# Two-layer GNN on one core: index lists requested one pair ahead, ten counted and six gathered tiles a pair, counts of four tiles made in the first layer

**Profile.** How to read it: one execution, slowest core, us unless ns; L and a number is a source line. 1 busy time by engine, 2 the same in 40 slices (tenths; PEclk the granted TensorE clock), 3 DMA queues, 4 the chain that set the end, 5 groups by cost and what they waited for, 6 DMA issues and landing times.

```text
span 3282.3 us, 80682 instructions
## 1 busy us (share of the span) xinstructions
PE 2522.7 (77%) x21341; PEld 1924.9 (59%) x21342; DVE 2581.4 (79%) x4954; ACT 2359.8 (72%) x5435; POOL 2255.3 (69%) x2290
## 2 busy tenths in 40 slices
PE   5777778777777777777777877488888888788887
PEld 3555555555555555555555555366666766666666
DVE  7999999999999999999999999755455545555555
ACT  4788878888878888787887888466565656666664
POOL 7677777777777777777777777456556556666663
PEclk9899999999999999999999999699898889999998
DMA  3222222222222222222222222233233333333332
GB/s 98 55 76 72 70 73 69 75 74 71 74 70 75 72 71 73 71 74 70 74 72 70 74 72 71 53 94 100 86 93 93 92 93 93 93 93 96 94 100 73
DMA packets 202600, 259.55 MB, mean 79 GB/s; under 512 B 113983, under 2 KB 176224, under 8 KB 202208
## 3 DMA queue, kind: packets, MB, share of 16 engines
q1 hardware_dynamic: 130434, 216.39, 18.9%
q0 software_dynamic: 72128, 42.69, 8.4%
HBM read 165.67 MB, written 93.22 MB: 79 GB/s over the span
## 4 chain that ended last, share of the span: by engine, by line
POOL 32%; issue 23%; DMA 15%; PE 14%; DVE 9%; ACT 4%; POOLq 1%; DVEq 1%; SPq 1%; ACTq 0%
POOL z_split L491 24%; DMA z_split<-table,idx 9%; POOL z_split L538 8%; DMA idx<-in_src_gathered 6%; PE last_bank L911 5%; DVE space_edges L1214 4%; PE banks L944 3%; ACT space_keys L607 3%; PE win_bank L763 3%; DVE space_edges L1207 2%; PE banks L854 2%; DVE space_edges L1199 1%; POOLq L516 1%; PE win_bank L929 1%; SPq L443 1%
## 5 line engine op out<-in xcount | busy, mean ns | idle before, releaser
L491 POOL DMA_INDIRECT z_split<-table,idx x1568 | 1513.1, 965 | 509.1 <-issue 471.3
L538 POOL DMA_INDIRECT z_split<-table,idx x686 | 699.3, 1019 | 443.1 <-DMA idx<-in_src_gathered 235.0
L854 PE MATMUL banks<-w_sb,space_edges 128*128 128x256 f32 x3136 | 774.2, 391 | 137.5 <-DVE space_edges L1214 132.2
L854 PEld LDWEIGHTS banks<-w_sb,space_edges 128*128 128x128 f32 x3136 | 592.2, 195 | 287.8 <-ACT space_edges L584 97.4
L763 PE MATMUL win_bank<-onehot,space_keys 128*32 128x128 f32 x3136 | 408.4, 287 | 352.0 <-issue 336.3
L763 PEld LDWEIGHTS win_bank<-onehot,space_keys 128*32 128x32 f32 x3136 | 343.3, 115 | 429.5 <-issue 420.8
L714 ACT ACTIVATE space_edges<-banks 128x1188 bf16<-128x1188 f32 x297 | 344.0, 1160 | 294.8 <-PE banks L944 282.4
L607 ACT ACTIVATE space_keys<-z_split,sh 128x24 f32<-128x24 f32 x1568 | 342.7, 301 | 254.5 <-DMA z_split<-table,idx 254.5
L592 ACT ACTIVATE space_edges<-neg_iota,neg_loc 128x128 f32<-128x128 f32 x1568 | 477.6, 395 | 0.7 <-DVE fallback_rows L1108 0.7
L944 PE MATMUL banks<-space_keys,is_part 128*128 128x396 bf16 x1782 | 431.6, 354 | 32.4 <-DVE space_keys L1445 22.4
L714 ACT ACTIVATE space_nodes<-banks 128x1188 bf16<-128x1188 f32 x297 | 343.9, 1161 | 143.2 <-PE banks L944 127.5
(11 more groups left out here) (141 smaller groups left out, 3003.6 us busy)
## 6 DMA issues: line engine op xcount, KB each, us to landing
pre_table<-space_nodes SPq DMA_DIRECT2D x96, 891.0 KB
space_edges<-pre_table SPq DMA_DIRECT2D x48, 891.0 KB
space_nodes<-pre_table SPq DMA_DIRECT2D x48, 891.0 KB, 4.5
z_split<-table,idx POOLq DMA_INDIRECT x2254
space_keys<-in_edge_t SPq DMA_DIRECT2D x196, 128.0 KB
idx<-in_src SPq DMA_DIRECT2D x196, 4.0 KB
sh<-in_sh SPq DMA_DIRECT2D x196, 16.0 KB
table<-h_split SPq DMA_DIRECT2D x5, 384.0 KB, 2.3
```

The source lines that it names most:

```text
L491: pool.indirect_dma_start(out=z[j][:, t, :], out_offset=None, in_=table_dram, in_offset=bass.IndirectOffsetOnAxis(ap=idx[j][:, t:t + 1], a ...
L538: pool.indirect_dma_start(out=z_split[u][:, t, :], out_offset=None, in_=table_2, in_offset=bass.IndirectOffsetOnAxis(ap=idx[u][:, t:t + 1] ...
L854: mm = pe.matmul(w_ps[q][:, t, :], hid[q][:, t * P:(t + 1) * P], w2_sb[:, :], start=True, stop=True)
```

**Starting point.**

| What | Before |
| --- | --- |
| Median of 3 runs (lowest to highest) | 3283.82 us (3282.05 to 3290.01) |
| Profiled execution, own time | 3284.03 us |
| Profiled execution, span of the trace | 3282.3 us |
| VectorE (DVE) busy | 2581.4 us, 79% of the span |
| TensorE matmuls (PE) busy | 2522.7 us, 77% |
| ScalarE (ACT) busy | 2359.8 us, 72% |
| GpSimd (POOL) busy | 2255.3 us, 69% |
| Indirect gathers, first layer (L491) | 1568, of 965 ns each |
| Indirect gathers, second layer (L538) | 686, of 1019 ns each |
| Mean granted TensorE clock | 0.944 of full speed |

**Task.**

```python
h = relu(layernorm(x))
# first layer: the message of an edge is a small tensor product,
# its weights made by an MLP of the edge's 32 features
hid = relu(edge_attr_32 @ W1 + b1)
w = (hid @ W2 + b2).reshape(e, 4, 8, 8)
m0 = ALPHA * (einsum('ei,eio->eo', s_e * sh0, w_000) + C110 * einsum('eim,em,eio->eo', v_e, sh1, w_110))
m1 = ALPHA * (einsum('ei,em,eio->eom', s_e, sh1, w_011) + einsum('eim,eio->eom', v_e * sh0, w_101))
x = x + concat(segment_sum(m0, dst) + ..., segment_sum(m1, dst) + ...)
# second layer: the message is the source's row itself
h = relu(layernorm(x))
x = x + (1.0 + eps) * h + segment_sum(h[src], dst)
```

**Patch.** In the second layer the index list of pair i+1 is now requested before the stored counts of pair i, so it no longer waits behind the wait for that pair's count products. Six tiles of a pair are gathered, in place of seven, and ten are counted; a row of the products' result is 120 wide, in place of 108. Four of the ten have their counts made in the first layer, in place of three of nine, so six remain to be counted in the second layer as before. The first layer has 12 rounds in a pair, in place of 9, two at every spot; the stored counts of a pair grow by a third. What is derived from these constants (tile masks, keys, buffers) follows.

```diff
-GATHERED = 7
+GATHERED = 6
 CTILES = 2 * TILES - GATHERED
 SPREAD = CTILES * SPAN
...
-PRE = 3
+PRE = 4
 FIRST_PRE = 2
 ONLINE = CTILES - PRE
-SPOTS = (2, 0, 2, 2, 1, 2)
+SPOTS = (2, 2, 2, 2, 2, 2)
 ROUNDS = 3 * PRE
...
+            def idx_in(i, u, gathers):
+
+                sp.wait_ge(s_z[1][u], 16 * GATHERED * gathers)
+                sp.dma_start(idx[u][:, 0:GATHERED], src_gathered[i, :, :]).then_inc(s_idx[1][u], 16)
+
+            def pre_in(i, u):
+
+                sp.wait_ge(s_counted, i - 1)
+                sp.dma_start(counts[u][:, 0:PRE, :, :].rearrange("p t s n -> p (t s n)"),
+                             pre_table[i, :, :]).then_inc(s_pre_in[u], 16)
+
+            idx_in(2, 0, 1)
             sp.wait_ge(s_pre_out, 16 * (PAIRS - FIRST_PRE))
-            with sp.Fori(1, PAIRS // 2) as n:
+            with sp.Fori(1, PAIRS // 2 - 1) as n:
                 for u in range(2):
-
-                    sp.wait_ge(s_z[1][u], 16 * GATHERED * n)
-                    sp.dma_start(idx[u][:, 0:GATHERED], src_gathered[2 * n + u, :, :]).then_inc(s_idx[1][u], 16)
-                    sp.wait_ge(s_counted, 2 * n + u - 1)
-                    sp.dma_start(counts[u][:, 0:PRE, :, :].rearrange("p t s n -> p (t s n)"),
-                                 pre_table[2 * n + u, :, :]).then_inc(s_pre_in[u], 16)
+                    idx_in(2 * n + u + 1, 1 - u, n + u)
+                    pre_in(2 * n + u, u)
+            idx_in(PAIRS - 1, 1, PAIRS // 2 - 1)
+            for i in range(PAIRS - 2, PAIRS):
+                pre_in(i, i % 2)
```

**Predicted.** The prediction took the list's latency in a two-pair loop to bound the second layer, with TensorE pacing it afterwards, and nearly full VectorE and GpSimd the first. 3284 - 215 + 50 gave about 3120 us, range 3050 to 3210.

**After the run.** The edit saved 6.7% of the run time.

The changed kernel takes 3065.87 us, the median of four runs (3064.72 to 3066.88), against 3286.91 us before. The ratio is 0.9326, with a 95% interval of 0.9306 to 0.9346. The profiled execution's span is 3065.0 us.

What follows compares the result with a forecast made beforehand.

Steps and rivals of the forecast that it cites:

- The two terms of the sum: Whole kernel: 215 us less in the second layer, 50 us more in the first.
- The 215 us of the sum: Second layer: 9.5 us a pair expected, 2.2 us less over 96 pairs, some 215 us saved.
- The list's latency is in the loop; take it out and TensorE sets the pace: Second layer: list's 3.78 us leaves the two-pair loop; TensorE's work falls from 9.7 to about 8.8 us a pair.
- One gather less fits GpSimd under TensorE: Second layer: one gather of about 1.3 us a pair goes; the remaining six, near 8 us, fit under TensorE's 9.5.
- The wider products: Second layer: count products widen from 108 to 120, adding about 0.5 us a pair on TensorE.
- the loss at the hand-overs: Second layer: some loss at TensorE's hand-overs to ScalarE, included in the expected 9.5 us a pair.
- The first layer loses 50 us: First layer: VectorE and GpSimd both nearly full, so 0.25 us more a group, 50 us over 192 groups.
- The fuller spots hold up ScalarE, the second layer gives back its gain: Rival, both layers: +190 us first, only -115 us second at 10.5 us a pair, near 3360 us; slower given 0.06.

**Why the prediction was right.**

**The main cause is the order of the requests.** With the index list requested one pair ahead and nothing else changed, the kernel took 3087.49 us in place of 3292.94, ratio 0.9377; the whole change took 3065.87, ratio 0.9326. With the tiles and counts changed but the list in its old place it took 3349.42 us, 1.8% more than before.

The measured time lies 54 us below the 3120 that were predicted. The two terms of the sum erred the same way: the second layer gained 24 us more than told and the first lost 35 us less; the start, the stretch between the layers and the end lost 7 us that the sum had left out. (The 215 us of the sum are 2.2 us over 98 pairs; over the 96 that it names they are 211.)

**"The list's latency is in the loop; take it out and TensorE sets the pace": right.** Before, SyncE asked for the list of pair i+1 only after it had waited for the count products of pair i-2 and issued the stored counts of pair i; now it does so a pair earlier, behind the products of pair i-3. In the kernel before the list took 3.8 us, then came seven gathers and their landing, and TensorE stood for 2 of 11.6 us a pair. Behind such a wait it also ran slower. The chain of the kernel before shows it in steps of the same work, the counting matmuls and count products, after a wait (start us, us, what), and TensorE's own row has the wait in brackets:

```profile
2537.03 0.98 PE win_bank L763 x7
2538.01 0.48 PE win_bank L929 x2
2538.49 0.99 PE banks L944 x3
2539.49 1.44 PE last_bank L911 x16
...
2543.32 0.50 PE banks L944 x3
```

```profile
2537.03 0.98 PE L763 MATMUL win_bank<-onehot,z_split 128*96 128x128 bf16 x7 [3.08 <-DMA z_split<-table,idx]
```

Three matmuls of 396 columns took 0.99 us soon after a wait of 3.08 us and 0.50 at 2543.32: the two levels of TensorE's clock, 1.2 and 2.4 GHz. The mean granted clock of that stretch was 0.91. With the order changed alone, TensorE did the same work at a granted clock of 1.00 in 8.71 us a pair in place of 9.61. So of the 1.98 us a pair that the order won, 0.90 is busy time, which the clock gave back, and 1.08 is the wait; this splits TensorE's time, and no run changed the one without the other. The Trainium skill, "TensorE: Matmul & The Clock Gate", part 1, says that an idle TensorE falls to half of its clock and gets it back by being busy; the steps above agree. Not every wait had a slower clock behind it: with the order alone TensorE still waited 34 times in 600 us, for 2.3 us at most, at a granted clock of 1.00.

**"One gather less fits GpSimd under TensorE": right, and it needs the order.** With the order alone, seven gathers at 1.39 us each set the pace, 9.64 us a pair, and TensorE still stood for 0.93 us. With six gathers GpSimd has 1.3 us a pair to spare and TensorE is busy for 99%: 9.05 us of work in 9.18. The wider products cost less than told, 9.05 against 8.71 us, 0.34 in place of about 0.5, one window matmul less included; the loss at the hand-overs that was expected, some 0.2 us, measured 0.13. So the second layer gave 239 us, where 215 had been expected: the loop was read rightly, and the sizes were each a little too large.

**"The first layer loses 50 us": right in sign, too large.** It lost 15. The prediction held VectorE and GpSimd both to be nearly full and put nearly all of VectorE's added work on the time, 0.25 us a group. VectorE's busy time grew as told, from 9.69 to 9.96 us a group (1729.77 us over 1390 gathers, times 8), but the group grew only from 10.31 to 10.39. What failed is that step onto the time. GpSimd paces the first layer: its gathers, with the gaps between them in which it waited for nothing, fill 1770 of the 1800 us before and 1769 after, 98%. VectorE's added comparison reaches the time by the gathers that it lengthens: their mean went from 962 to 969 ns, 11 us over 1568 gathers. The rest fell into waits: VectorE's for ScalarE's scalings fell from 58.8 to 32.5 us in the 1800 us, and ScalarE's for the gathers from 221.5 to 76.3. The room does not last: when the same comparison was added once more, the gathers took 995 ns on average, and 36 of about 50 us reached the time.

**"The fuller spots hold up ScalarE, the second layer gives back its gain": it did not come.** Two copies at each spot fit into ScalarE's wait for the gathers. The second layer came out at 9.18 us a pair, not the 10.5 of that rival. The larger load of stored counts, however, is a real danger in the old order: made a third larger in the kernel before, by a load that nothing reads, it cost 100 us (ratio 1.0291). The changed kernel has loads of the same size and shows no wait of TensorE for gathered rows.

**What to carry to other kernels.**

Where an engine that is not full waits at regular times, follow the chain around its whole loop: a short transfer that an in-order queue issues behind another request's wait carries that wait, and asking for it one round earlier cost nothing here. Look for a slower clock behind a wait of TensorE; here it was nearly half of the time a pair that the new order saved (0.90 of 1.98 us). Shift work between engines after the latency is out of the loop, not instead: the same shift lost 1.8% with the old order and won 0.5 to 0.7% with the new one.

**What the runs showed of the hardware that was not expected.**

With the tiles and counts changed but the list in its old place, the 1188 KB of stored counts were issued 0.4 us after a pair's last gather began. That gather landed 6.1 us after its start, where the kernel before has 2.3 to 2.5, though the two go through different queues (the profile lists a hardware queue and a software queue). With the load alone made as large in the kernel before, about half of the last gathers on the chain landed after 3.1 to 5.2 us. The Trainium skill, "DMA: Bandwidth & Descriptors", section "SWDGE vs HWDGE vs iDMA", says that both kinds of queue feed the same DMA engines, which take turns between them; the later landing agrees with that, and no run here measured the turns themselves. In the changed kernel a list of 3.0 KB took a median of 4.8 us, issued 0.6 to 0.9 us behind that load.

A comparison on VectorE (128x1188, bf16 from f16, 0.52 to 0.54 us) lengthens a gather on GpSimd that runs beside it. In the first layer of the changed kernel, gathers that overlap one took 1046 ns on average, the others 944. With one more such comparison a pair the figures are 1134 and 945 ns. So work on an engine that does not set the pace can reach the time through the one that does.
